# Adjacency rows laid out per partition: one row of 1.8 MB instead of 56 rows of 32 KB

### What does this kernel compute?

```python
h = jnp.maximum(_layernorm(x, axis=-1), 0.0)
adj_hat = adj + jnp.eye(adj.shape[0])
d = 1.0 / jnp.sqrt(adj_hat.sum(axis=1))
norm_adj = d[:, None] * adj_hat * d[None, :]
return x + (norm_adj @ h) @ W.T + b
```

### Which lines change?

The host lays `adj_rows` out in another way. Before, it is 56 tiles x 128 partitions x 8192 elements, each row followed by 64 elements (256 B) of padding; neighbouring partitions of a chunk lie 33,024 B apart. After, it is 128 partitions x (56 x 8192) elements, each partition's 56 rows one behind the other, followed by 1088 elements (4352 B) of padding; neighbouring partitions lie 1,839,360 B apart. A chunk is the same 128 x 2048 numbers as before, in the same order, into the same buffers.

```diff
 PAD = 64
+ROW_PAD = 17 * PAD
...
-                sp.dma_start(chunk_of(n), adj_rows[tile, :, first:first + width]
+                sp.dma_start(chunk_of(n), adj_rows[:, N * tile + first:N * tile + first + width]
                              ).then_inc(landed(n)[0], 16)
...
-        rows = adj[order[:FT * P]].reshape(FT, P, N)
+        rows = adj[order[:FT * P]].reshape(FT, P, N).transpose(1, 0, 2).reshape(P, FT * N)
         cols = adj[own].T[order].reshape(TILES // 2, 2, P, OWN).transpose(0, 2, 1, 3)
-        rows = np.pad(rows, ((0, 0), (0, 0), (0, PAD)))
+        rows = np.pad(rows, ((0, 0), (0, ROW_PAD)))
         cols = np.pad(cols.reshape(TILES // 2, P, 2 * OWN), ((0, 0), (0, 0), (0, PAD)))
```

### What did one profiled run look like?

How to read it: one execution, slowest core, us unless ns; L and a number is a source line. 1 busy time by engine, 2 the same in 40 slices (tenths; PEclk the granted TensorE clock), 3 DMA queues, 4 the chain that set the end, 5 groups by cost and what they waited for, 6 DMA issues and landing times.

```text
span 841.3 us, 2989 instructions; the slowest of 8 cores (838.7 to 841.3 us)
## 1 busy us (share of the span) xinstructions
PE 357.2 (42%) x618; PEld 155.8 (19%) x618; DVE 336.7 (40%) x477; ACT 258.7 (31%) x296; POOL 320.8 (38%) x403
## 2 busy tenths in 40 slices
PE   0253253333324322524334343435343345798646
PEld 0121021111111100101111111112111112333435
DVE  3334234234244333444334433334443344443545
ACT  1323223322332232233223333323332234433432
POOL 5544554542634375475642244134223422220000
PEclk9966756666766867757866786666667666799967
DMA  8999999999999999999999999999999999999994
GB/s 258 342 339 333 339 336 339 337 334 338 344 331 340 333 336 341 326 344 337 339 328 342 340 340 338 333 333 337 337 337 337 342 335 335 333 337 340 336 339 168
DMA packets 39332, 278.34 MB, mean 331 GB/s; under 512 B 4369, under 2 KB 4754, under 8 KB 5778
## 3 DMA queue, kind: packets, MB, share of 16 engines
q1 hardware_dynamic: 39314, 278.15, 98.2%
HBM read 277.09 MB, written 1.05 MB: 331 GB/s over the span
## 4 chain that ended last, share of the span: by engine, by line
DMA 85%; ACT 5%; issue 5%; POOL 2%; DVE 2%; PE 1%; SPq 0%; POOLq 0%; DVEq 0%
DMA chunk<-adj_rows 85%; ACT chunk L348 5%; DVE parts L413 1%; POOL lane_sums L312 1%; POOL lane_sums L311 1%; PE banks L534 1%; SPq L239 0%; POOL h_own L296 0%; POOL root L336 0%; DVE newton_row L419 0%; POOL rstd L270 0%; DVE stats L400 0%; POOLq L84 0%; DVE scale L434 0%; DVE newton_row L421 0%
## 5 line engine op out<-in xcount | busy, mean ns | idle before, releaser
L475 PE MATMUL banks<-t_tiles,dh 128*128 128x512 f32 x416 | 293.1, 870 | 453.3 <-ACT dh L380 453.3
L413 DVE TENSOR_REDUCE parts<-chunk 128x1 f32<-128x2048 f32 (+1 forms) x114 | 256.4, 2249 | 257.5 <-DMA chunk<-adj_rows 257.3
L348 ACT ACTIVATE chunk<-chunk 128x2048 f32<-128x2048 f32 (+1 forms) x113 | 213.7, 1891 | 440.2 <-DMA chunk<-adj_rows 440.2
L475 PEld LDWEIGHTS banks<-t_tiles,dh 128*128 128x128 f32 x416 | 114.4, 289 | 630.6 <-issue 620.6
L336 POOL TENSOR_TENSOR root<-total,minus_half 128x1 f32<-128x1 f32 x56 | 31.0, 554 | 327.3 <-DVE total L458 327.0
L458 DVE TENSOR_REDUCE total<-parts 128x1 f32<-128x5 f32 (+1 forms) x56 | 8.9, 158 | 157.6 <-ACT chunk L348 157.5
L311 POOL TENSOR_TENSOR lane_sums<-lane_sums,t_tiles 128x1024 f32<-128x1024 f32 x28 | 65.6, 2342 | 4.5 <-DMA t_tiles<-adj_cols 4.0
L312 POOL TENSOR_TENSOR lane_sums<-lane_sums,t_tiles 128x1024 f32<-128x1024 f32 x28 | 65.6, 2344 | 2.2
L296 POOL TENSOR_SCALAR x_ring<-x_ring,meanvar 128x256 f32<-128x256 f32 x56 | 63.7, 1146 | 2.9
L291 POOL TENSOR_SCALAR var_eps<-meanvar 128x2 f32<-128x2 f32 x32 | 7.3, 228 | 149.8 <-DVE meanvar L404 149.6
L380 ACT ACTIVATE dh<-x_ring,scale 128x256 f32<-128x256 f32 x52 | 26.4, 508 | 121.9 <-DVE scale L434 121.9
(11 more groups left out here) (47 smaller groups left out, 110.8 us busy)
## 6 DMA issues: line engine op xcount, KB each, us to landing
chunk<-adj_rows SPq DMA_DIRECT2D x222, 1024.0 KB, 19.6
t_tiles<-adj_cols SPq DMA_DIRECT2D x28, 1024.0 KB, 20.0
x_ring<-x_rows SPq DMA_DIRECT2D x7, 1024.0 KB, 22.7
t_own<-adj_cols SPq DMA_DIRECT2D x4, 1024.0 KB, 22.1
chunk<-adj_rows SPq DMA_DIRECT2D x3, 512.0 KB, 15.5
x_own<-x_rows SPq DMA_DIRECT2D x1, 1024.0 KB, 25.5
out_rows<-x_own SPq DMA_DIRECT2D x3, 256.0 KB, 2.3
chunk<-adj_rows SPq DMA_DIRECT2D x1, 320.0 KB, 16.0
```

What stands on the lines that cost most here:

```text
L348: nc.scalar.activation(rows, rows, ACT.Copy, accum_out=parts[:, tile, i:i + 1]).then_inc(act_summed, 1)
L413: nc.vector.tensor_reduce(parts[:, tile, i:i + 1], chunk_of(n), AX, ALU.add).then_inc(dve_summed, 1)
L475: last = nc.tensor.matmul(m_ps[:, IH * f + k, :], features[:, P * f:P * f + P], t_of(tile)[:, BANK * k:BANK * k + BANK], start=start, stop ...
```

### How long did it take before?

| | |
|---|---|
| time, median of 3 runs | 842.18 us (840.92 to 843.0) |
| profiled execution, its own time | 843.42 us |
| span, slowest core (7) | 841.3 us |
| spans of the 8 cores | 838.7 to 841.3 us |
| busy: PE, DVE, ACT, POOL | 42%, 40%, 31%, 38% |
| read from memory, written | 277.09 MB, 1.05 MB |
| share of the 16 DMA engines' span on the load queue | 98.2% |
| mean rate over the span | 331 GB/s |
| mean granted TensorE clock of the cores | 0.703 to 0.723 |

### Did it help?

Change in run time: +0.9%.

The changed kernel took 849.6 us (median of 4 runs, 848.83 to 852.28), the kernel before 842.59 us on the same chip (4 runs, 840.92 to 843.27). The ratio is 1.009, with a 95% interval of 1.007 to 1.0111: slower by 7.0 us.

What follows compares the result with a forecast made beforehand. The prediction took the kernel to be bound by its loads: 278 MB at an unchanged 338 GB/s, about 823 us, plus some 19 us of start and tail, a change of zero, gave 842.5 us, range 834 to 866.

Steps and rivals of the forecast that it cites:

- likeliest case: Whole kernel: time within 0.3% of the kernel before, forecast 842.5 us, chance 0.47.
- That only the rate of the loads counts: Where the change acts, loads bind: DMA share 1.00, 337 to 338 GB/s, chain 85% chunk loads, both consuming engines wait.
- That the rate does not depend on where the pieces lie: Chunk loads: moving pieces from 33,024 B to 1,839,360 B apart costs nothing; the rate stays 338 GB/s.
- The rival, that pieces far apart lose rate: Chunk loads: rate falls 3%, 338 to 328 GB/s, adding 25 us, about 867 us; slower by over 0.3%: chance 0.33.
- The gain by an unbroken stream for each partition: Chunk loads: more evenly spread streams might bring 1%, about 834 us; faster by over 0.3%: chance 0.2.

### Why was the prediction right in its bound and its range, and wrong in its likeliest case?

The prediction was 842.5 us, most likely no change, with a range of 834 to 866 us and a chance of 0.33 for slower. The changed kernel took 849.6 us against 842.59 us, ratio 1.009 (1.007 to 1.0111).

- **That only the rate of the loads counts: right.** The chain that ended last was 85% loads of chunks before and after, the summing engines were busy for as long as before (256.4 and 213.7 us), and the mean span of the cores grew by 6.1 us with the fall of the rate: 337 GB/s on every core from 25 to 825 us before, 334 or 335 after.
- **That the rate does not depend on where the pieces lie: wrong.** This is the step that failed. It was argued from column tiles whose 8 KB pieces lie 8,448 B apart and land in 20.0 us, against 19.6 us for chunks with pieces 33 KB apart. Three things were wrong in that. First, a landing time holds the wait behind the transfers ahead in the queue and is no price of its own layout: in the kernel before, chunks landed in 22.6 us between 25 and 125 us and in 16.4 us between 650 and 750 us, at 337 and 338 GB/s, and with the chunks laid out just as the column tiles, the two still landed in 19.3 and 20.4 us. Second, the equal rates of those two stretches were taken as support that the layout of column tiles costs as much as that of chunks, but only 6 of the 31 loads issued in the first were of `adj_cols`; a price of 1% on these would, by estimate, move the rate by 0.2%, less than the last digit of the rates, 1 GB/s. Third, the comparison ended at 33 KB, while the change goes to 1.8 MB. The loss sets in not far behind: with pieces 37 KB apart the kernel took 1.0006 times the time before (0.9997 to 1.0015), with pieces 66 KB apart 1.0051 (1.0033 to 1.0069).
- **The rival, that pieces far apart lose rate: the right direction, with a size more than three times too big.** It was priced at 3% of rate, 338 to 328 GB/s, 25 us. Measured were a fall from 337 to about 335 GB/s and 7.0 us in the first timing, and from 341 to 340 GB/s and 4.0 us (836.45 against 832.5 us) on another chip. Nor does the loss grow with distance beyond that: pieces 66 KB, 295 KB and 1.8 MB apart cost 0.51%, 0.5% and 0.52% on that other chip. That the range held is owed to this overpriced rival: its 867 us, which the range itself left out by 1 us, put the upper bound so high that a loss of 7 us lay well inside.
- **The gain by an unbroken stream for each partition: absent.** No layout that was run was faster than the kernel before.

**The main cause.** The change takes neighbouring pieces of a chunk from 33 KB to 1.8 MB apart, and with all eight cores loading at once that lowers the rate at which each gets its data, from 337 to about 335 GB/s. Three facts show it. The padding alone does nothing (1.0006 with the old rows and 4,352 B of padding), and long rows lose 0.4 to 0.5% with 256 B, with 4,352 B and with 33,024 B of padding, so neither the padding nor the remainder of the step modulo 256 KB, which goes with it, is the cause. The loss is the same, within the intervals, for all distances tried from 66 KB up. And it is gone when one core runs alone: 680.6 us with the layout before and 680.61 us with that of the change, both at 422 GB/s where the loads bind. They bind for most of that run (their queue fills 99.0 and 99.1% of its span, and for some 90 us the chain leads through GpSimd and VectorE), so that a price which every core paid in its own transfers would have shown there, unless it hides under what else holds a lone core at 422 GB/s. With that reservation the loss is one of competition for what the cores share.

The Trainium skill, in HBM Reference, section Specifications (TRN2), says that the two cores of a pair share the bandwidth of their memory and that one streaming alone goes well above its share, to about 425 GB/s. The trace agrees on the latter with 422 GB/s. The Trainium skill puts the share with both streaming at about 358 GB/s; the measured 337 to 341 GB/s of these kernels is below it, and the measurement decides.

**What stays open.** Which part of what the cores share is spared by pieces 33 KB apart was not measured. Nor was the distance of the pieces varied by itself: in every layout with the full loss a partition's rows of two or more tiles follow one another, and with the pieces 66 KB apart the step also leaves 256 B modulo 64 KB, where the steps of 33 and 37 KB leave 33,024 and 37,120 B. It is not distance alone: with the pieces of a chunk nearly touching, 8,448 B apart, the kernel took 1.0021 times the time before (1.0011 to 1.003, on a third chip), so that the best distances tried are the middle ones, 33 and 37 KB. Nor is it settled why the same kernel lost 0.9% in the first timing (1.007 to 1.0111) and 0.5% on the other chip (1.0034 to 1.007), two intervals that just touch, or why the loss shows as gaps between packets in the change (packets took 813.3 us as a mean of the cores, against 813.4 us of the old layout with 4,352 B of padding) and as longer packets with pieces 66 KB apart (818.3 us). Long rows with 33,024 and 256 B of padding lie between, with 815.7 and 816.6 us.

### What carries over to other kernels?

Where the loads fill the queue from start to end and all cores load at once, even a layout that changes no byte, no piece size and no order of the loads is worth a timing: here it moved the time by 0.5 to 0.9% one way. Do not price a layout by the median from issue to landing in a full queue, and do not carry a comparison of 8 KB with 33 KB distances to one of 1.8 MB; read the rate and the DMA share over one long stretch of every core, and run the two layouts on one core to see whether a difference goes with the competition, keeping in mind that a lone core may meet another limit, here at 422 GB/s.

### What did the runs show of the hardware?

- A load-bound kernel of 8 KB pieces runs at 337 to 341 GB/s for each of eight cores and at 422 GB/s on one core alone; 832.5 us fell to 680.6 us.
- The same kernel took 842.59 us in the first timing and 832.5 to 833.2 us later on two chips, a difference of 1.1 to 1.2%, which is more than the change did in either of its timings. That the first was on yet another chip is inferred from this difference.
- With eight cores loading, the widest spread (239 MB for a chunk) cost 0.44% and a step of 256 B modulo 256 KB 0.54% on one chip; the most that any of these layouts cost was the 0.9% of the change in the first timing.
- Chunks of one layout landed 22.6 us after their issue in one stretch and 16.4 us in another, at the same rate within 1 GB/s.
